# Attention scores of a head as one full-array product, with the maxima left on row halves

### What does this kernel compute?

```python
q = jnp.einsum('btd,mdhk->mbhtk', n1, mha_wq) + mha_bq[:, None, :, None, :]
kk = jnp.einsum('btd,mdhk->mbhtk', n1, mha_wk) + mha_bk[:, None, :, None, :]
v = jnp.einsum('btd,mdhk->mbhtk', n1, mha_wv) + mha_bv[:, None, :, None, :]
scores = jnp.einsum('mbhtk,mbhsk->mbhts', q, kk) / jnp.sqrt(jnp.float32(KD))
attn = jax.nn.softmax(scores, axis=-1)
ctx = jnp.einsum('mbhts,mbhsk->mbthk', attn, v)
mha_out = jnp.einsum('mbthk,mhkd->mbtd', ctx, mha_wo) + mha_bo[:, None, None, :]
```

### What does the change do?

A head's six stacked terms now fill all 128 rows: the four main terms on the head's own half as before, and the other two terms and the spare rows on the other half, so that a score tile is one product. `kst` and `qst` are indexed by the head's place in its pair instead of by the first or second product. The scores go out one a slot instead of two in every second slot. The maxima keep their form on row halves. Each stacking transfer is split in two, one for each head of the pairs. For the first batch, where the stacking is done with selecting products, those are re-arranged in the same way, with three accumulating products a tile. All slot lists are new; for `AHEAD` the slots that hold maxima go from 42, 52 and 48 (first, middle, last period) to 36 in each, with 64 pairs in all as before. A warming loop ahead of the first work uses four float32 products where there were six in another format.

```diff
-    PARTS = ((0, 1), (0, 2))
-    ROWS = slice(2, P, P // 4)
+    HALVES = (slice(0, HALF), slice(HALF, P))
+    SPARE = (slice(2, HALF, HALF // 2), slice(HALF + 2, P, HALF // 2))
...
-        VALUES, COPY, TURN = 0, 3, 7
+        VALUES, COPY, TURN = 1, 3, 7
...
         MIDDLE = dict(
...
-            AHEAD="2000100110111211100010201000100110001100210001000000000021120020"
-                  "1001000110202101110100011020120010010000200101001001100010000000")
+            AHEAD="0200200200020012010020100000010102020010012010000000000002302000"
+                  "0100000020302000020000020030000500200000010003000010011001000000")
...
-            def pick(order):
-
-                for which, j, h in order:
-                    for i in range(2):
-                        if j not in PARTS[i]:
-                            continue
-                        u = uses["pick", which, h, i] if j else take("pick", which, h, i)
-                        ins = e.matmul(psum[:, u.bank, :], chosen[:, which, i, PARTS[i].index(j), h, :], parts[:, which, j, :],
-                                       start=j == 0, stop=j > 0)
-                        if j:
+            def pick(tiles):
+
+                us = [take("pick", *tile) for tile in tiles]
+                for j, made in enumerate((split_hi, split_mid, split_lo)):
+                    e.wait_ge(made, tiles[0][0] + 1)
+                    for u, (which, par, h) in zip(us, tiles):
+                        ins = e.matmul(psum[:, u.bank, :], chosen[:, which, par, j, h, :], parts[:, which, j, :], start=j == 0,
+                                       stop=j == 2)
+                        if j == 2:
                             ins.then_inc(u.full, 1)
...
                 for par, u in enumerate([take("max", b, qq, j, t, par) for par in range(2)]):
-                    own = slice(HALF * par, HALF * (par + 1))
-                    e.matmul(psum[:, u.bank, :], qst[own, 0, h // 2, t * P:(t + 1) * P],
-                             kst[own, 0, h // 2, :], start=True, stop=True).then_inc(u.full, 1)
+                    own = HALVES[par]
+                    e.matmul(psum[:, u.bank, :], qst[own, par, h // 2, t * P:(t + 1) * P],
+                             kst[own, par, h // 2, :], start=True, stop=True).then_inc(u.full, 1)
...
             def score(b, qq, g, j):
-                h, q_ = qq * QUAD + 2 * j, b * NQ + qq
+                h, q_ = qq * QUAD + j, b * NQ + qq
                 if g == 0 and j == 0:
-                    e.wait_ge(rows_in[q_ % 2], 16 * (q_ // 2 + 1))
-                us = [take("score", b, qq, g, 2 * j + par) for par in range(2)]
-                for i in range(2):
-                    for par, u in enumerate(us):
-                        own = slice(HALF * par, HALF * (par + 1))
-                        ins = e.matmul(psum[:, u.bank, :], kst[own, i, h // 2, g * P:(g + 1) * P],
-                                       qst[own, i, h // 2, :], start=i == 0, stop=i == 1)
-                        if i:
-                            ins.then_inc(u.full, 1)
+                    e.wait_ge(rows_in[q_ % 2], 32 * (q_ // 2 + 1))
+                u = take("score", b, qq, g, j)
+                e.matmul(psum[:, u.bank, :], kst[:, h % 2, h // 2, g * P:(g + 1) * P], qst[:, h % 2, h // 2, :], start=True,
+                         stop=True).then_inc(u.full, 1)
...
-            warm_clock(6)
+            keep_clock(4)
...
-                            if j % 2 == 0:
-                                score(b, qq, g, j // 2)
+                            score(b, qq, g, j)
...
                         if TERMS[which][k] == j:
-                            e.dma_start((kst, qst)[which][k % MAIN:P:MAIN, k // MAIN, p0:p0 + HP, :], parts[:, n % 2, j, :]
-                                        ).then_inc(stacked[which][m][c], 16)
+                            for par in range(2):
+                                base = HALF * (par if k < MAIN else 1 - par)
+                                e.dma_start((kst, qst)[which][base + k % MAIN:base + HALF:MAIN, par, p0:p0 + HP, :],
+                                            parts[HALVES[par], n % 2, j, :]).then_inc(stacked[which][m][c], 16)
```

More of the change, by code:

```diff
@@ L210, in build @@
         prob = sb("prob", [P, 2, QUAD, S])
+        CHOICE = 2 * 2 * 3 * HP * P
+        chosen = prob[:].rearrange("p g j s -> p (g j s)").bitcast(BF16)[:, 0:CHOICE].rearrange(
+            "p (w r j h k) -> p w r j h k", w=2, r=2, j=3, h=HP)
         ctxs = sb("ctxs", [P, S])
@@ new lines, in build @@
+            DVE_A=slots(-8, "bn0:0 bn1:0 bn2:0 bn3:0 var:0 qn0:0 qn1:0 qn2:0 qn3:12 fa:4 lf:2 F:0 g:3 G:3 M:4 cols:6 "
[3 rows of a table added]
+            DVE_C={},
+            DVE_S=slots(-1, "s3:11 s4:3 s5:9 s6:4 s7"),
+            ACT_A=slots(-8, "kT0:4 kT1:0 qT0:3 qT1:0 gpart grow1:0 grow0:6 fa:21 mask00:0 mask01:0 mask02:0 mask03 "
+                            "mask10:0 mask11 mask12 mask13:0 mask20 mask21:4 mask22:0 mask23:0 mask30:4 mask31:0 "
+                            "mask32:5 mask33:0 decexp:9 sq0:10 sq1:20 n1T0:0 n1T1 p0 p1:15 p2:3 p3:22 pv0:0 pv1:0 logits"),
@@ L345, in build @@
+            AHEAD="3000014000020000206010031001110002020010020010000002000002010000"
+                  "0001101010000010000200120020004000010000001100300020000001000000")
         MIDDLE = dict(
[L346 to L349, removed]
+            PE_A=slots(4, "kT0:0 kT1:6 qT0:0 qT1 gates gsum:17 cols:17 cd0:0 cd1:5 st0:0 st1:0 st2:4 num0:6 num1 num2:0 "
+                          "num3:21 n1T0:0 n1T1:3 p0:4 p1:8 p2:4 p3:8 pv0:17 pv1:0 logits"),
@@ L358, in build @@
[L358 to L364, removed]
@@ new lines, in build @@
+            DVE_S=slots(6, "s4:3 s5:15 s6:3 s7"),
+            ACT_A=slots(4, "kT0 kT1:5 qT0:0 qT1 gpart grow1:0 grow0 fa:18 mask00:0 mask01:0 mask02:0 mask03:0 mask10:0 "
+                           "mask11:2 mask12 mask13:0 mask20:0 mask21:4 mask22:4 mask23:0 mask30:0 mask31:0 mask32:0 "
+                           "mask33:2 decexp:22 sq0:5 sq1:11 n1T0:0 n1T1:4 p0:5 p1:8 p2:3 p3:8 pv0:17 pv1:0 logits"),
+            ACT_C=slots(-1, "cxT00:0 cxT01:13 cxT10:0 cxT11:33 n2T0 n2T1:7 logits:6 hid00:0 hid01:0 hid02:2 hid03:14 "
+                            "hid10:0 hid11 hid12:0 hid13"),
@@ new lines, in build @@
+            ACT_S=slots(4, "p4:3 p5:16 p6:0 p7:13 v0:7 v1"),
+            POOL_A=slots(-1, "pw:4 vcopy:17 mask0:5 mask1:2 mask2:0 mask3:2 vw hw:3 hs:0 hn:29 x2:23 r1:15 r5:0 s0:0 "
+                             "s1:0 s2:0 s3"),
+            POOL_C=slots(1, "acc0:19 r1"),
+            POOL_S=slots(-1, "s4:0 s5:13 s6:17 s7"),
+            SP_A=slots(-1, "ctx:0 x:11 gi:5 G:76 s0:6 s1:3 s2:21 s3"),
+            SP_C=slots(48, "w10:0 w20:27 w11:0 w21:23 out"),
+            SP_S=slots(-1, "s4:15 s5:18 s6:29 s7"),
@@ L388, in build @@
-            ACT_S=slots(5, "p4:2 p5:13 p6 p7:8 v0:12 v1"),
+            ACT_C=slots(-1, "cxT00:5 cxT01:6 cxT10:2 cxT11:34 n2T0 n2T1:4 logits:8 hid00:2 hid01:0 hid02:0 hid03:18 "
+                            "hid10:50 hid11:2 hid12:0 hid13"),
+            ACT_S=slots(4, "p4:3 p5:15 p6 p7:6 v0:7 v1"),
             POOL_A={},
-            POOL_C=slots(52, "acc0:5 r1"),
-            POOL_S=slots(3, "s4 s5:6 s6:0 s7"),
+            POOL_C=slots(4, "acc0:25 r1"),
+            POOL_S=slots(-1, "s4:0 s5:0 s6:4 s7"),
@@ L392, in build @@
             SP_A={},
[L393 to L396, removed]
+            SP_C=slots(45, "w10:3 w20:15 w11:69 w21:3 out"),
+            SP_S=slots(7, "s4:2 s5:26 s6:6 s7"),
+            AHEAD="0203010200020000023003000120000200010020000001000101010000030020"
+                  "0200200002020020020110000110010300000002000001004000000000010100")
@@ L420, in freed_at @@
             if period is None or not 0 <= period < B:
-                return now + (2 if kind == "score" and which[-1] % 2 else 1)
+                return now + 1
             plan = FIRST if period == 0 else LAST if period == B - 1 else MIDDLE
@@ L477, in parts_read @@
             if b == 0 and n < 4:
-                return uses["pick", which, HP - 1, 1].full, uses["pick", which, HP - 1, 1].n
+                return uses["pick", which, 1, HP - 1].full, uses["pick", which, 1, HP - 1].n
             return loaded(which, m, c, b if n > 1 else b - 1)
@@ L505, in keep_clock @@
                     e.matmul(psum[:, VB, 0:2 * P], ident[:], ident[:].unsqueeze(1).to_broadcast([P, 2, P]), start=True,
[L506 to L511, removed]
                              stop=True)
@@ L666, in stage_a @@
                             yield f"pick{h}"
-                            pick([(which, j, h) for which in range(2) for j in range(3)])
+                            for which in range(2):
+                                for par in range(2):
+                                    pick([(which, par, h)])
                     yield f"p{n}"
@@ L679, in router @@
                 logits(u, mbc, rw, M)
-            def pick(order):
-                for which, j, h in order:
```

(99 more changed lines are left out.)

82 lines of the change are left out of this document (32 added, 50 removed), and 12 rows, old and new, of the table DVE_A.

### What does the profiler show before the change?

One profiled execution on the slowest core, in us unless ns is written; L12 is line 12 of the kernel. 1 busy time (PEld: TensorE's weight loads), 2 busy tenths in 40 slices (PEclk: granted clock), 3 DMA queues, 4 the chain that ended last, 5 costly groups with the idle time before them and its releaser, 6 DMA issues.

```text
span 1398.6 us, 25195 instructions
## 1 busy us (share of the span) xinstructions
PE 1353.3 (97%) x8671; PEld 639.5 (46%) x8672; DVE 1090.8 (78%) x2368; ACT 885.8 (63%) x1693; POOL 371.5 (27%) x360
## 2 busy tenths in 40 slices
PE   7889999999999999999999999999999999999999
PEld 4633433455344543445444453445434454443356
DVE  6769987978789777987779787897879877787621
ACT  3256667775677656775577756776567755756751
POOL 8613151113413033223142133130332231330000
PEclk9999999999999999999999999999999999999999
DMA  4013012211311213211132103112131211212002
GB/s 118 17 46 99 24 58 88 77 54 31 107 66 66 69 39 114 76 62 47 46 114 77 54 31 106 63 70 69 39 114 69 68 48 46 84 47 69 17 1 90
DMA packets 90711, 90.34 MB, mean 65 GB/s; under 512 B 14880, under 2 KB 85664, under 8 KB 89692
## 3 DMA queue, kind: packets, MB, share of 16 engines
q1 hardware_dynamic: 90588, 88.73, 19.3%
HBM read 35.05 MB, written 4.25 MB: 28 GB/s over the span
## 4 chain that ended last, share of the span: by engine, by line
PE 79%; issue 8%; DVE 6%; ACT 5%; POOL 1%; DVEq 0%; ACTq 0%; POOLq 0%
PE psum L913 15%; PE psum L930 13%; PE psum L744 8%; PE psum L881 8%; PE psum L897 7%; PE psum L862 7%; PE psum L500 6%; PE psum L529 4%; DVE mx L1433 3%; PE psum L779 2%; ACT prob L1745 2%; PE psum L617 2%; PE psum L590 1%; PE psum L627 1%; PE psum L505 1%
## 5 line engine op out<-in xcount | busy, mean ns | idle before, releaser
L1745 ACT ACTIVATE prob<-psum 128x512 f32<-128x512 f32 x1024 | 555.3, 605 | 314.3 <-PE psum L930 206.4
L1433 DVE TENSOR_REDUCE mx<-psum 128x1 f32<-128x512 f32 x1024 | 642.6, 681 | 81.0 <-PE psum L897 78.7
L913 PE MATMUL psum<-qst,kst 64*128 64x512 bf16 x2048 | 296.2, 379 | 7.0 <-ACT prob L1745 3.8
L930 PE MATMUL psum<-prob,vst 128*17 128x512 f32 x2048 | 246.0, 595 | 0.6 <-ACT prob L1745 0.2
L897 PE MATMUL psum<-kst,qst 64*128 64x512 bf16 x1024 | 184.3, 379 | 9.9 <-DVE mx L1433 4.0
L913 PEld LDWEIGHTS psum<-qst,kst 64*128 64x128 bf16 x2048 | 75.8, 95 | 184.2 <-issue 136.4
L1896 POOL CAST parts<-resid 128x512 bf16<-128x512 f32 x64 | 40.8, 638 | 326.0 <-DVE resid L1304 326.0
L897 PEld LDWEIGHTS psum<-kst,qst 64*128 64x128 bf16 x1024 | 53.0, 93 | 142.6 <-issue 94.9
L881 PE MATMUL psum<-w,cxT 128*128 128x256 f32 x448 | 110.3, 393 | 0.0
L862 PE MATMUL psum<-n2T,x 128*128 128x512 f32 x224 | 103.2, 603 | 0.0
L930 PEld LDWEIGHTS psum<-prob,vst 128*17 128x17 f32 x2048 | 46.1, 96 | 122.4 <-issue 92.9
(11 more groups left out here) (251 smaller groups left out, 1703.2 us busy)
## 6 DMA issues: line engine op xcount, KB each, us to landing
kst<-parts SPq DMA_DIRECT2D x186, 128.0 KB, 2.1
qst<-parts SPq DMA_DIRECT2D x186, 128.0 KB, 2.1
cmat<-G_dram SPq DMA_DIRECT2D x7, 1024.0 KB, 4.6
x<-in_L_ffn_fw SPq DMA_DIRECT2D x14, 512.0 KB, 3.7
w<-in_L_ffn_fw SPq DMA_DIRECT2D x14, 512.0 KB, 3.8
xbuf<-in_x SPq DMA_DIRECT2D x8, 512.0 KB, 4.9
kin<-in_ctx SPq DMA_DIRECT2D x8, 512.0 KB, 4.0
out<-acc SPq DMA_DIRECT2D x7, 512.0 KB, 3.2
```

The lines of the kernel that those rows point to most:

```text
L913: ins = e.matmul(psum[:, u.bank, :], kst[own, i, h // 2, g * P:(g + 1) * P], qst[own, i, h // 2, :], start=i == 0, stop=i == 1)
L930: ins = e.matmul(psum[32 * j:32 * j + VW, VB, :], vst[:, g, h, :], prob[:, g % 2, j, :], start=g == 0, stop=g == NT - 1, tile_position=(0, ...
L1433: e.tensor_reduce(mx[:, qq, par, j, t:t + 1], psum[:, u.bank, :], AX, ALU.max).then_inc(u.free, 1)
L1745: e.activation(prob[:, g % 2, j, :], psum[:, u.bank, :], ACT.Exp).then_inc(u.free, 1)
```

### How long did it take before?

| | before |
|---|---|
| median of 3 runs, us | 1400.85 |
| the profiled execution's own time, us | 1400.36 |
| its span in the trace, us | 1398.6 |
| granted TensorE clock, mean | 0.994 of full |
| TensorE (PE) busy | 1353.3 us, 97% |
| VectorE (DVE) busy | 1090.8 us, 78% |
| ScalarE (ACT) busy | 885.8 us, 63% |
| GpSimd (POOL) busy | 371.5 us, 27% |

### What was predicted before the run?

The prediction took TensorE's own stream as the limit. Saving 26 us of switches and 5 us of small gaps, less 3.4 us for the first batch, it summed to about 27 us saved: 1374 us, range 1350 to 1398.

### What happened to the run time?

The edit cost 0.71% of the run time.

The kernel after takes 1410.55 us, the median of four runs (1408.87 to 1413.54), against 1400.91 us before, now the median of four: a ratio of 1.0071 with a 95% interval of 1.0058 to 1.0084. It is 9.6 us slower, where 27 us less was forecast.

A forecast was written before the change was run, and what follows sets the result against it.

The forecast's parts named there:

- TensorE's own stream sets the time: Around the change TensorE is the limit, busy 169.59 of 171.00 us, so the length of its own stream counts.
- switches: TensorE changing between full-array and half-array work: 14.1 us a period before, 10.8 after, saving 3.3, or 26 us in eight.
- small gaps: Gaps between half-array pairs on TensorE, about 1 us in 100, partly close with one score a slot: 5 us more saved.
- the start: The first batch needs 48 selecting products instead of 32, costing 3.4 us if on the path.
- a full product costs the same stream as the halves it replaces: Score products get no shorter: four half-array products serve two heads in 0.43 us, two full products take the same.
- larger groups fill the banks and wait for VectorE: Larger groups of maxima fill the PSUM banks and wait for VectorE's reductions, 681 ns each; named as a counter-effect.
- the strongest way to the other side: Late operands, TensorE stalls of 4 to 5 us a period and a longer start give about 1410 us; slower: chance 0.11.
- late transfers: Twice as many stacking transfers, issued one after another at about 0.63 us each, bring operands late.

### Why was the prediction wrong?

**That TensorE's own stream sets the time.** This held before the change (TensorE was busy for 169.59 us of a stretch of 171.00), and the forecast took it to hold after. It was the step that failed: the sum took 26 us for switches and 5 us for small gaps, less 3.4 us for the start, and nothing for TensorE's waits for VectorE, though it named them. The main cause of the outcome is that TensorE now waits for PSUM banks that hold maxima VectorE has not yet reduced, and for the work of VectorE behind them. The waits for the reductions and the copy after them were 13.8 us over the span before and 22.9 us after (20.0 us in the trace of a run that differs in the warming loop alone and has the records of all products), and each also empties the array: a score ends 0.38 us after a start from idle and adds 0.21 us in a full stream. What shows the cause is the pair of runs with shortened reductions (416 instead of 681 ns, half of the keys left out): the old kernel fell from 1399.7 to 1389.3 us, the new one from 1410.6 to 1379.7 us. With that load taken away the change gains 9.6 us; with it, it loses 9.6 us by the runs of the result and 10.9 us by these. The 20.5 us between the two reliefs are what this part of VectorE's work costs the new kernel over the old. From the forecast to the result it is 37 us, so some 16 us are left, which no run separates. Estimates from the traces: the small gaps did not give their 5 us, TensorE's waits for ScalarE grew by 0.9 us a period of one batch (some 7 us in eight), and the switches gave about 0.7 us a period less than forecast (some 5 us).

**That a full product costs the same stream as the halves it replaces, and that switches are saved.** Right in kind, and somewhat too large in size. A score adds 0.21 us behind full-array work, half of the 0.43 us that two heads took, and the big projections lost their extra 0.2 us behind scores. The forecast counted 57 runs of half-array work a period before, from a count in 100 us and a period of 171 us; a period took 163.3 us and has 50, and 36 after, as the plan says. It left out two things. A full score behind value products pays about 0.11 us as a half-array one did, 16 times a period. And a score behind maxima pays only 0.11 us, not the 0.19 us of a float32 product. With 50 entries of 0.11 us and 36 exits of about 0.18 before, and 36 entries, 17 exits into scores and 16 scores behind values of 0.11 each and 10 exits of 0.18 after, the saving is 12.0 less 9.4, about 2.6 us a period where 3.3 us were forecast. With the shortened reductions the undisturbed middle periods took 160.2 to 160.9 us against 162.0 to 162.6 us in the old kernel, so 1.8 us a period came through. The Trainium skill's page "TensorEngine Tiling (Array Packing)", section "Key Properties", says that a change of the tiling mode drains TensorE; the traces agree, with 0.11 us to enter the row halves and 0.11 to 0.20 us to leave them.

**That small gaps close, worth 5 us.** Wrong in sign. TensorE waited 1.3 us in a middle period before; in the changed kernel it waited about 3.5 us. That is 2.2 us without the refills of the array, nearly the whole of the saved switches, and with the refills the middle period grew from 163.3 to 164.2 us. The waits for VectorE grew from 0.9 to 1.8 us and those for ScalarE from 0.5 to 1.4 us; with shortened reductions those for VectorE fell to 0.3 us and those for ScalarE stayed at 1.4 us.

**That larger groups fill the banks and wait for VectorE.** It was named, but its size was not subtracted; the strongest way to the other side put it at 4 to 5 us a period and landed at 1410 us together with late transfers and a longer start. The time was that of the rival, with part of its reasons: all waits of TensorE grew by 2.2 us a period and late transfers took no part, so that its figure met the measured one is in part luck. The 372 transfers for each operand took 2.0 us to land, as 186 took 2.1 us before, and no wait for them is among TensorE's larger ones. Also, it isn't the size of a single group: with the one group of five pairs split in two the kernel still took 1412.4 us, and the waits moved to the products behind. Seven pairs within four slots are fourteen reductions, 8.5 us of VectorE, however they are cut.

**What set form and lists against each other.** With the new form and the old lists the kernel took 1433.6 us, as each of 52 groups of maxima a period became a switch of its own (the maxima rose from 17.1 to 22.2 us a period). With the old form and the new lists it took 1481.3 us. So the new form needs few groups, and the new lists supply them by bunching the maxima. VectorE is busy for 77% of the span only, but doesn't keep up with the bunches. That either half of the change alone is slower than both together is shown; the share of bunching in the 1481.3 us is not, as those lists suit paired scores badly in other ways too.

**The start.** 3.4 us were set aside for the longer selection. In the profiled executions the part up to the first score exponential grew by 1.4 us and the first period by 4.4 us. In that period TensorE's waits for reductions and the copy behind them grew from 5.0 to 7.4 us (worked out from the trace), and a stretch of 6.8 us at the lower clock fell into it, which before fell ahead of it. With short reductions the first period took 134.5 us against 135.5 in the old kernel, so the loss there goes with VectorE's load; but neither of these two had a stretch at the lower clock in it, so the runs don't separate the two causes. With the old warming loop and 3.4 us at the lower clock the period took 141.5 us instead of 142.9. At the very start, memsets of 2.62 us that the change put between VectorE's operations seem to be in TensorE's way (it waits 4.98 us, up to 27.45 us, for a scan that stands behind two of them). That the lower clock costs part of the loss is argued only. The warming loop put back gained nothing (1412.6 us). Its one execution at a mean granted clock of 0.993 took 1408.0 us and its other three, at 0.988 or 0.989, 1412.6 to 1413.5 us. The clock differed between the kernels too (0.988 to 0.990 after, 0.994 to 0.998 before), but also with short reductions (0.991 to 0.993 against 0.995 to 0.996), where the changed kernel was the faster. So it may be some us of the 9.6, and it isn't what turned the order.

### What carries over to other kernels?

Where an engine is 99% busy, an edit that shortens its stream is worth only what the next engine can follow: look at how densely the new order feeds that one, over a few microseconds and not over the span. Products on parts of the array are cheap in runs and dear when alone (here a pair of maxima adds 0.21 us in a run and 0.32 us behind full-array work, and 0.11 to 0.20 us at the next product); gathering them into few groups trades switches for bursts of work at their consumer. How much of a burst the seven PSUM banks between the two can hide was not measured here. To price such a trade, shorten the consumer's work in both versions: the difference of the two gains is what the consumer costs the new version more than the old.

### What did the runs show of the hardware?

- A change between full-array and row-half work costs TensorE about 0.11 us on the way in, 0.11 us out into a bf16 product and about 0.20 us out into large float32 ones; a score behind the value products, which use 17 columns each side by side, pays 0.11 us too, while large float32 products behind full scores pay nothing (3.43 us for eight).
- A reduction of 128 x 512 float32 elements from PSUM took 681 ns and one of 128 x 256 took 416 ns: half of the columns saved 265 ns and not half of the time. The two rows give an estimate of 151 ns that doesn't depend on the columns (2 x 416 - 681). The Trainium skill's page "VectorE: DVE Perf Modes", section "The TRN2 errata", gives 120 + FD cycles at 0.96 GHz for PSUM operands, by which the two would be 658 and 392 ns, estimates by that page; the trace has 23 and 24 ns more, and the difference between the two, 267 ns by the page, agrees.
- TensorE's granted clock went to its lower level (1.2 instead of 2.4 GHz) from 24.6 to 38.3 us in the profile of the new kernel, where it stands idle for 4.98 us, up to 27.45 us, behind VectorE. The same stretch before (busy us by engine, then the granted clock) had hardly any idle time and the full clock; first before, then after:

```profile
20.00:40.00 20.00, 19.74 (x143) 15.30 (x142) 11.34 (x26) 9.43 (x26) 16.45 (x25) 1.00 0.11 28
```
```profile
20.00:40.00 20.00, 15.02 (x72) 9.25 (x70) 11.71 (x18) 6.72 (x23) 13.50 (x16) 0.66 0.08 26
```

The new kernel was 4.4 us ahead a little earlier: its gate products began at 8.43 us instead of 12.83 us, as five small operations of VectorE ahead of them, which had taken 4.0 to 4.3 us each and side by side in the old kernel, took 0.17 us. Then memsets of the stacks, 2.62 us each, stand in VectorE's row between the operations that lead to the scan TensorE waits for, one of them at 21.58 us directly ahead of the first scan. The lead of 4.4 us shrank to 0.7 us (27.45 against 28.13 us), and with the lower clock the products of queries and keys behind it began at 37.94 us instead of 33.68 us.
